# Two attention layers and an MLP on one core: the MLP's normalisation moved behind the low parts, first fc1 tiles moved into the last attention slots, weight splits one slot earlier, block 0 normalised pair by pair

## The chip, the core and the metric

The kernel runs on one core of a Trainium2 chip. The metric is the device time of the whole program in microseconds. The engines are TensorE (PE in the rows; PEld are its weight loads), VectorE (DVE), ScalarE (ACT), GpSimd (POOL) and SyncE (SP), which here only issues DMAs.

## The reference

All arithmetic is fp32. `x` and `ctx` are 64 x 64 x 256 (batch, token, feature), that is 4096 tokens of 256 features.

```
# layer 0, per batch: attention over the 256 features of 64 channels
Mn = Wn @ inorm(x) + bn ; Mm = Wm @ inorm(ctx) + bm ; Ml = Wl @ ctx + bl
A = softmax(Mn^T @ Mm) ; x = Wo @ (Ml @ A^T) + bo + x

# twice: cross attention, 16 heads of 128, 64 queries on 64 keys and one bias key
h = layer_norm(x) * scale + offset
q = h @ wq + bq ; k = [ctx @ wk + bk, bias_k] ; v = [ctx @ wv + bv, bias_v]
x = x + softmax(q @ k^T / sqrt(128)) @ v @ wo + bo

# MLP, 1024 hidden
h = layer_norm(x) * scale + offset
x = x + gelu(h @ w_fc1 + b_fc1) @ w_fc2 + b_fc2
```

## The kernel before

**Precision.** Large matmuls are made of three: each factor is split into a high part (ScalarE copies it to the short format, `..._hi`) and a low part (the difference, on VectorE or POOL, `..._lo`), and hi·hi, hi·lo and lo·hi are added up in PSUM.

**Stages.** A first stage works through 32 pairs of batches for layer 0 (`z_...` names), five to six microseconds each. Then 4096 tokens are 8 blocks of 512 for each attention layer, 16 blocks in all, and each block is 8 slots ("super slots", U = 0 to 127; u = U mod 8). A slot takes two of the block's four groups of 128 tokens for one group of four heads. Last come 8 MLP blocks of 512 tokens: fc1 makes 8 tiles of 128 hidden features (`m_fc1`, L1135), ScalarE applies GELU (L669) and makes the high part `g_hi` (L673), VectorE the low part `g_lo` (L907), and fc2 (`m_fc2`, matmuls in L1149) contracts them.

**Order in a slot.** `projections(U)` names the projection tiles of the next group of heads and where they stand: `first` before the transposes of the probabilities, `middle` before the product with v, `end` behind it. On TensorE a slot is: logits (L1063), output of the slot before (L1079), `first`, transposes (L1097), `middle`, values (L1115), `end`. The tiles go to the two PSUM banks `ps_pr` in turn, as `bank_plan` works out. There are no projections left for slots 126 and 127. VectorE and ScalarE have their own fixed order with waits on semaphores: maximum, subtraction (L837), exponential (L623), sum, scaling to `p_sb` (L852), copies of the transposes to `pt_sb` (ScalarE L628 and VectorE L865), high and low part of the context (L638, L871).

**Weights.** A group of a weight matrix is split when it is first needed: ScalarE makes the high part (`split_high`, L565), POOL the low part (`split_low`, L480); `SPLITS` says in which slot. `BIAS_ROWS` places the small products W of wo with the value biases (L1023). The low part of wo's group waits for its W. The fc1 and fc2 weights stand in wq's place and are split in slots 122, 124, 126 and 127.

**Normalisation and turning.** Block g+1 is normalised by VectorE while block g is worked on: statistics (`ln_stats`), `rstd` on POOL (`rstd_of`, `m_rstd` L484 and L486), scaling and a transpose of 32 x 32 squares; SP then stores the squares turned (four DMAs) and loads the block with features on the partitions. For block 0 all this is done during layer 0, statistics in pair 18 and normalisation in pair 22.

**MLP order.** VectorE's order for block b:

```python
for j in range(FT):
    e.wait_ge(S.m_ghi, b * FT + (j + 1))
    e.tensor_tensor(g_lo[:, j, :], ...)            # L907
    if j == 1 and b + 2 < BLOCKS: m_stats(b + 2)       # L880, L884
    if j == 4 and b + 2 < BLOCKS: m_normalise(b + 2)   # L890, L894
```

POOL's order is: add `b_fc2` to the residual of block b (L519, once its load is in), then `rstd` of block b+2. SP's order is: load of block b+2, store of the result of b-1, load of the residual (both in `x_st`), then the turned store and load of block b+1 (`m_turn`).

Of the kernel before, what the change touches and what calls it, by code (L numbers as in the profile page):

```python
# [60 lines left out]
BIAS_ROWS = {1: 1, 3: 2, 5: 3, 61: 4, 63: 5, 65: 6, 67: 7}  # L61
# [18 lines left out]
PROLOGUE = ([("Q", n) for n in range(HG)] + [("K", 0), ("V", 0), ("K", 1), ("K", 2), ("V", 1), ("K", 3)]  # L80
            + [("V", 2), ("V", 3), ("W", 0)])


def bank_plan():

    seq = list(PROLOGUE)
    for U in range(LAST):
        for part in projections(U):
            seq += part
    return {use: (n % 2, seq[n - 2] if n > 1 else None) for n, use in enumerate(seq)}, seq[-2:]  # L90


PLAN, PLAN_END = bank_plan()


PROLOGUE_SPLITS = {("Q", 0): ("k", 0), ("Q", 1): ("v", 0), ("V", 0): ("k", 1), ("V", 1): ("v", 1)}
SPLITS = {0: [("k", 2), ("o", 0)], 1: [("v", 2)], 2: [("k", 3), ("o", 1)], 3: [("v", 3)], 4: [("o", 2)], 6: [("o", 3)],
# [3 lines left out]

# [5 lines left out]
class Space:  # L107
# [5 lines left out]
    def put(self, name, shape, dtype=F32, at=None):  # L113
# [3 lines left out]
        if at is None:  # L117
            at = self.at
            self.at += (size + 31) // 32 * 32
# [5 lines left out]
def build(nc, x, ctx, ctx_t, zw, zb, weights, rows, bo, b2, out):  # L125
    base = (nc.sbuf_base + 31) // 32 * 32
# [100 lines left out]
    x_ld ct_ld res_ld x_st_ok st_done mv_done eps_done rs_done xn_done xt_done xt_st xt_ld  # L227
# [22 lines left out]
    def evac_of(use):  # L250

        kind, idx = use
        return {"Q": S.q_ev, "K": S.k_ev, "V": S.v_ev, "W": S.w_ev, "R": S.prm_ok}[kind], idx + 1
# [5 lines left out]
    with nc.Block() as block:  # L259
# [3 lines left out]
        def _(e):  # L263
# [40 lines left out]
            for i in range(ZPAIRS):  # L304
# [5 lines left out]
                if i == 25:  # L310
                    turn(0)
# [54 lines left out]
            def m_turn(b):  # L366
                e.wait_ge(S.m_xt, b)
                for a in range(P // 32):
                    e.dma_start(by_square[b + m0, a], m_st[b % 2][32 * a:32 * a + 32].rearrange("f p (b t) -> f p b t", t=32)).then_inc(S.m_xt_st, 16)
                e.wait_ge(S.m_xt_st, b * (P // 32) * 16)  # L370
                e.dma_start(m_t[b % 2][:], by_feature[b + m0]).then_inc(S.m_xt_ld, 16)

            for g in range(ALL):
# [21 lines left out]
                if g + 1 == ALL:  # L395
                    m_turn(1)
# [16 lines left out]
            m_turn(2)  # L413

            def m_residual(b):
# [5 lines left out]
            for b in range(1, BLOCKS):  # L421
# [3 lines left out]
                m_residual(b)  # L425
# [786 lines left out]
```

## Time and profile before

| | |
|---|---|
| median of 3 runs | 2357.41 us (2357.32 to 2359.21) |
| profiled execution | 2357.61 us, its span 2355.8 us, mean TensorE clock 0.989 |
| TensorE busy | 2292.1 us, 97% |
| VectorE, ScalarE, POOL busy | 1424.9 us (60%), 993.0 us (42%), 282.4 us (12%) |
| DMA | 105.82 MB, mean 45 GB/s |

The span goes from the first to the last instruction. Busy shares are of the span. The clock is the share of full speed that TensorE was granted. Where a row names a releaser, `[4.05 <-DVE g_lo L907]`, the engine was idle so long before the instruction, and that is what it waited for. Fc1 of MLP block 1 starts at 2160.79 us of the span, that of block 6 at 2306.25 and that of block 7 at 2329.27.

### The profile page before, as it was taken

What the parts mean: (1) busy time and instruction counts of PE and PEld (TensorE: products, weight loads), DVE (VectorE), ACT (ScalarE), POOL (GpSimd) and SP (SyncE); (2) the same over time, 40 slices, a digit from 0 to 9 for tenths busy, and PEclk for the clock granted to TensorE, in tenths of its full rate; (3) what the DMA queues carried; (4) which work ended last, traced back from release to release, by engine and by line L of the source; (5) the groups of instructions that cost most, each with busy time, mean ns of one, the idle gap of its engine ahead of it and who ended that gap; (6) DMA issues with size and microseconds to landing.
All of it is one profiled execution on the core that took longest, in us unless ns stands there. A gap on an engine that the chain in (4) does not pass through costs nothing.

```text
span 2355.8 us, 40812 instructions
## 1 busy us (share of the span) xinstructions
PE 2292.1 (97%) x16715; PEld 1960.4 (83%) x16715; DVE 1424.9 (60%) x3019; ACT 993.0 (42%) x1729; POOL 282.4 (12%) x341
## 2 busy tenths in 40 slices
PE   8998999999999999999999999999999999997889
PEld 6776888888888888888888888888888888886778
DVE  7996556565656565656665656565656565665443
ACT  6775343434343434343534343434343434335444
POOL 4443110000000000001321000000000000011110
PEclk9999999999999999999999999999999999999999
DMA  5331001010101010103120101010101010212331
GB/s 178 119 83 36 19 10 45 10 46 10 46 10 46 10 45 10 46 29 108 64 55 10 46 10 43 13 40 15 44 12 41 15 38 18 55 56 78 92 91 54
DMA packets 169124, 105.82 MB, mean 45 GB/s; under 512 B 104525, under 2 KB 154091, under 8 KB 168939
## 3 DMA queue, kind: packets, MB, share of 16 engines
q1 hardware_dynamic: 168938, 103.21, 15.4%
q8 instruction: 134, 2.20, 0.4%
q14 instruction: 52, 0.42, 0.1%
HBM read 73.83 MB, written 29.36 MB: 44 GB/s over the span
## 4 chain that ended last, share of the span: by engine, by line
PE 89%; DVE 3%; issue 3%; DMA 2%; POOL 2%; ACT 1%; SPq 0%; POOLq 0%; ACTq 0%
PE ps_pr L982 45%; PE ps_o L1079 15%; PE ps_c L1115 9%; PE ps_l L1063 5%; PE ps_o L1149 4%; PE ps_l L954 3%; PE ps_l L1097 2%; PE ps_o L974 1%; PE ps_c L964 1%; DMA x_st<-x_scratch 1%; POOL x_st L519 1%; DMA out<-x_st 1%; PE ps_pr L943 1%; PE ps_pr L939 1%; PE ps_pr L946 1%
## 5 line engine op out<-in xcount | busy, mean ns | idle before, releaser
L871 DVE TENSOR_TENSOR cx_lo<-ps_c,cx_hi 128x512 fp32r<-128x512 f32 x256 | 177.0, 691 | 297.2 <-ACT cx_hi L638 297.2
L623 ACT ACTIVATE s_sb<-s_sb 128x520 f32<-128x520 f32 x128 | 81.8, 639 | 579.7 <-DVE s_sb L837 579.7
L579 ACT ACTIVATE q_sb<-ps_pr,prm 128x512 f32<-128x512 f32 x256 | 176.3, 689 | 350.6 <-PE ps_pr L982 350.5
L1079 PE MATMUL ps_o<-w_hi_o,cx_hi 128*128 128x256 f32 x1024 | 300.4, 293 | 5.5 <-POOL w_lo_o L480 5.5
L1079 PE MATMUL ps_o<-w_lo_o,cx_hi 128*128 128x256 f32 x1024 | 287.3, 281 | 0.0
L1079 PE MATMUL ps_o<-w_hi_o,cx_lo 128*128 128x256 f32 x1024 | 287.0, 280 | 0.0
L865 DVE COPY pt_sb<-ps_l 64x512 f32<-64x512 f32 x128 | 88.9, 695 | 308.0 <-PE ps_l L1097 308.0
L1115 PEld LDWEIGHTS ps_c<-pt_sb,v_sb 128*128 128x128 f32 x2048 | 249.4, 192 | 13.2 <-ACT pt_sb L628 1.7
L982 PE MATMUL ps_pr<-h_hi,w_hi_q 128*128 128x512 f32 x640 | 254.3, 397 | 0.8 <-DVE h_lo L743 0.8
L982 PE MATMUL ps_pr<-h_lo,w_hi_q 128*128 128x512 f32 x640 | 254.1, 397 | 0.0
L982 PE MATMUL ps_pr<-h_hi,w_lo_q 128*128 128x512 f32 x640 | 254.0, 397 | 0.0
L1115 PE MATMUL ps_c<-pt_sb,v_sb 128*128 128x128 f32 x2048 | 250.7, 276 | 1.7 <-ACT pt_sb L628 1.2
L583 ACT ACTIVATE k_sb<-ps_pr,prm 128x512 f32<-128x512 f32 x256 | 176.1, 688 | 177.4 <-PE ps_pr L982 177.4
L982 PE MATMUL ps_pr<-c_hi,w_hi_k 128*128 128x512 f32 x512 | 213.1, 416 | 0.0
L982 PE MATMUL ps_pr<-w_hi_v,c_hi 128*128 128x512 f32 x512 | 212.7, 415 | 0.0
L1079 PEld LDWEIGHTS ps_o<-w_hi_o,cx_hi 128*128 128x128 f32 x1024 | 193.7, 189 | 14.5 <-POOL w_lo_o L480 6.1
L982 PE MATMUL ps_pr<-c_hi,w_lo_k 128*128 128x512 f32 x512 | 202.0, 395 | 0.0
L982 PE MATMUL ps_pr<-c_lo,w_hi_k 128*128 128x512 f32 x512 | 201.6, 394 | 0.0
L982 PE MATMUL ps_pr<-w_lo_v,c_hi 128*128 128x512 f32 x512 | 201.3, 393 | 0.0
L982 PE MATMUL ps_pr<-w_hi_v,c_lo 128*128 128x512 f32 x512 | 201.1, 393 | 0.0
L1079 PEld LDWEIGHTS ps_o<-w_lo_o,cx_hi 128*128 128x128 f32 x1024 | 194.0, 189 | 0.0
L1079 PEld LDWEIGHTS ps_o<-w_hi_o,cx_lo 128*128 128x128 f32 x1024 | 193.9, 189 | 0.0
(149 smaller groups left out, 4238.5 us busy)
## 6 DMA issues: line engine op xcount, KB each, us to landing
x_st<-x_scratch SPq DMA_DIRECT2D x41, 512.0 KB, 3.9
x_turned<-x_st SPq DMA_DIRECT2D x68, 128.0 KB, 3.3
x_t<-x_turned SPq DMA_DIRECT2D x17, 512.0 KB, 3.6
ct_st<-ctx_t SPq DMA_DIRECT2D x16, 512.0 KB, 4.9
x_scratch<-x_st SPq DMA_DIRECT2D x16, 512.0 KB, 2.9
w_raw_q<-weights SPq DMA_DIRECT2D x12, 512.0 KB, 4.3
z_x<-x SPq DMA_DIRECT2D x32, 128.0 KB, 2.3
z_s<-ctx SPq DMA_DIRECT2D x32, 128.0 KB, 2.2
```

The lines of the kernel that those rows point to most:

```text
L579: e.activation(q_sb[:, place(idx), :], ps_pr[bank][:], ACT.Identity, bias=parameter(0, layer)[:, head:head + 1]).then_inc(S.q_ev, 1)
L583: e.activation(k_sb[:, place(idx), :, 0:Q], ps_pr[bank][:].rearrange("p (a c) -> p a c", c=Q), ACT.Identity, bias=parameter(1, layer)[:, h ...
L623: e.activation(s_sb[:], s_sb[:], ACT.Exp, scale=SCALE).then_inc(S.exp_done, 1)
L865: e.tensor_copy(pt_sb[64:128, :, 1::2, :], ps_l[64:128, 0, :].rearrange("p (i b t) -> p i b t", i=4, b=2)).then_inc(S.pt_hi, 1)
L871: e.tensor_tensor(cx_lo[:, i, :], ps_c[i][:], cx_hi[:, i, :].bitcast(F32), ALU.subtract).then_inc(S.cxlo_done, 1)
L954: ins = e.matmul(ps_l[:, b, 256 * tc:256 * tc + 256], z_mn[:, b, P * tc:P * tc + P], z_mm[:], start=True, stop=True)
L982: ins = e.matmul(dst, a, b, start=(n == 0), stop=(n == len(terms) - 1))
L1063: ins = e.matmul(ps_l[64 * b:64 * b + 64, i, KEYS * j:KEYS * j + KEYS], q_sb[:, at, t:t + Q], k_sb[:, at, 2 * (p0 + i) + b, :], start=True ...
L1079: ins = e.matmul(ps_o[ph][:, D * i:D * i + D], a[:, i, col], b[:, hg, D * hh:D * hh + D], start=(hg == 0 and i == 0 and hh == 0 and n == 0 ...
L1097: ins = e.transpose(ps_l[:, 0, P * i:P * i + P], p_sb[:, 2 * i:2 * i + 2, :].rearrange("p a c -> p (a c)"), ident[:])
L1115: ins = e.matmul(ps_c[i][:, o:o + P], v_sb[:, p0 + i, o:o + K], pt_sb[:, 2 * i + j, blocks, :], start=True, stop=True)
L1149: ins = e.matmul(ps_o[p // 2][:, D * (p % 2):D * (p % 2) + D], g[:, j, t], w, start=(j == 0 and n == 0), stop=(j == FT - 1 and n == 2))
```

## The change

1. **MLP normalisation.** `m_stats(b+2)` now follows all eight `g_lo` and the low part of h; `m_normalise(b+2)` stands between the two additions of the result. SP's `m_turn` is split in `m_turn_out` and `m_turn_in`; the turned store of block b+1 is issued ahead of the result's store, the turned load behind the residual's load.
2. **First MLP tiles in the last slots.** The eight fc1 tiles of block 0 are a new kind "F" in `projections`: four in slot 126 and four in slot 127. GELU and `g_hi` on ScalarE and `g_lo` on VectorE are in the slots' `evac`.
3. **Weight splits.** o0 is split at the end of the prologue, o1, o2 and o3 in slots 1, 3 and 5 in place of 2, 4 and 6; the W products move from slots 1, 3, 5 to 0, 2, 4 and W0 forward in the prologue. The high parts of wq's groups are made in pairs 10, 14, 18 and 22 of layer 0 in place of 28 to 31, that of the context in pair 26 in place of 31.
4. **Block 0.** Its statistics are taken pair by pair (four pieces of 128 tokens) in pairs 14 to 17, aggregated in 19, scaled in 22 to 25 and transposed in 23 to 26; `rstd` moves from 20 to 22 on POOL, the turned store from 25 to 28 on SP.
5. **Addresses.** SBUF buffers are placed at multiples of 64 bytes, before at multiples of 32.

```diff
-BIAS_ROWS = {1: 1, 3: 2, 5: 3, 61: 4, 63: 5, 65: 6, 67: 7}
+BIAS_ROWS = {0: 1, 2: 2, 4: 3, 61: 4, 63: 5, 65: 6, 67: 7}
...
+    elif U == LAST - 2:
+        first, middle, end = [("F", 0), ("F", 1)], [("F", 2)], [("F", 3)]
+    elif U == LAST - 1:
+        first, middle, end = [("F", 4), ("F", 5)], [("F", 6)], [("F", 7)]
...
-PROLOGUE = ([("Q", n) for n in range(HG)] + [("K", 0), ("V", 0), ("K", 1), ("K", 2), ("V", 1), ("K", 3)]
-            + [("V", 2), ("V", 3), ("W", 0)])
+PROLOGUE = ([("Q", n) for n in range(HG)] + [("K", 0), ("V", 0), ("W", 0), ("K", 1), ("K", 2), ("V", 1), ("K", 3)]
+            + [("V", 2), ("V", 3)])
...
-SPLITS = {0: [("k", 2), ("o", 0)], 1: [("v", 2)], 2: [("k", 3), ("o", 1)], 3: [("v", 3)], 4: [("o", 2)], 6: [("o", 3)],
+PROLOGUE_SPLITS = {("Q", 0): ("k", 0), ("Q", 1): ("v", 0), ("V", 0): ("k", 1), ("V", 1): ("v", 1), ("K", 3): ("o", 0)}
+SPLITS = {0: [("k", 2)], 1: [("v", 2), ("o", 1)], 2: [("k", 3)], 3: [("v", 3), ("o", 2)], 5: [("o", 3)],
...
+Q_SPLITS = (10, 14, 18, 22)
...
-            self.at += (size + 31) // 32 * 32
+            self.at += (size + 63) // 64 * 64
...
-                if i == 25:
+                if i == 28:
                     turn(0)
...
-            m_turn(2)
...
+            for b in range(1, BLOCKS):
+                if b + 2 < BLOCKS:
+                    e.wait_ge(S.m_xraw, b)
+                    m_load(b + 2)
+                if b + 1 < BLOCKS:
+                    m_turn_out(b + 1)
                 e.wait_ge(S.m_out, b * 2)
                 e.dma_start(tok(ob[b - 1]), x_st[:]).then_inc(S.m_sto, 16)
                 e.wait_ge(S.m_sto, b * 16)
                 e.dma_start(x_st[:], tok(scr[b + m0])).then_inc(S.m_rld, 16)
...
+                if b + 1 < BLOCKS:
+                    m_turn_in(b + 1)
...
-                if i == 20:
+                if i == 22:
                     rstd_of(0)
...
+            split_low("o", 0, 0)
...
+                elif kind == "F":
+                    gelu(0, idx, bank)
...
+            def gelu(b, j, bank):
+                n = b * FT + j
+                e.wait_ge(S.m_fc1, n + 1)
+                e.wait_ge(S.prm_ok, LAYERS + 1)
+                ge(e, S.m_glo, n - 3)
+                e.activation(g_raw[:, j % 4, :], ps_pr[bank][:], ACT.Gelu, bias=prm[:, LAYERS % 2, j:j + 1]).then_inc(S.m_gelu, 1)
+                e.wait_ge(S.m_gelu, n + 1)
+                if b > 0 and j == 0:
+                    e.wait_ge(S.m_fc2, b * 2)
+                e.activation(g_hi[:, j, :], g_raw[:, j % 4, :], ACT.Copy).then_inc(S.m_ghi, 1)
...
-                if i >= ZPAIRS - GROUPS:
-                    split_high("q", i - (ZPAIRS - GROUPS), 0)
-                if i == ZPAIRS - 1:
+                if i in Q_SPLITS:
+                    split_high("q", Q_SPLITS.index(i), 0)
+                if i == 26:
                     context_high(0)
...
+                if 14 <= i < 14 + PAIRS:
+                    first_stats(i - 14)
+                if i == 19:
+                    first_aggregate()
+                if 22 <= i < 22 + PAIRS:
+                    first_normalise(i - 22)
+                if 23 <= i < 23 + PAIRS:
+                    first_turn(i - 23)
...
+                for use in first:
+                    evac(use)
                 e.wait_ge(S.t_done, U + 1)
...
+                for use in middle:
+                    evac(use)
...
             for b in range(BLOCKS):
-                for j in range(FT):
-                    e.wait_ge(S.m_ghi, b * FT + (j + 1))
-                    e.tensor_tensor(g_lo[:, j, :], g_raw[:, j % 4, :], g_hi[:, j, :].bitcast(F32), ALU.subtract).then_inc(S.m_glo, 1)
-                    if j == 1 and b + 2 < BLOCKS:
-                        m_stats(b + 2)
-                    if j == 4 and b + 2 < BLOCKS:
-                        m_normalise(b + 2)
+                if b > 0:
+                    for j in range(FT):
+                        gelu_low(b, j)
                 if b + 1 < BLOCKS:
                     m_xlo(b + 1)
+                if b + 2 < BLOCKS:
+                    m_stats(b + 2)
                 e.wait_ge(S.m_res, b + 1)
                 for i in range(2):
                     e.wait_ge(S.m_fc2, b * 2 + (i + 1))
                     dst = x_st[:, 2 * i:2 * i + 2, :].rearrange("p a d -> p (a d)")
                     e.tensor_tensor(dst, ps_o[i][:], dst, ALU.add).then_inc(S.m_out, 1)
+                    if i == 0 and b + 2 < BLOCKS:
+                        m_normalise(b + 2)
```

## Rows read from the trace of the kernel before

**Rows 1.** Busy time by stretch: bounds, length, us busy per engine, clock, DMA.

```profile
105.16:141.00 35.84, 32.32 (x192) 24.78 (x192) 34.10 (x104) 24.57 (x79) 15.07 (x21) 1.00 0.23 67
146.36:178.48 32.12, 31.89 (x192) 24.82 (x193) 29.93 (x91) 25.41 (x80) 13.82 (x19) 1.00 0.35 91
178.48:198.57 20.09, 12.99 (x72) 8.72 (x73) 15.22 (x29) 14.26 (x35) 9.89 (x6) 0.92 0.06 20
231.47:252.20 20.73, 18.20 (x121) 14.93 (x121) 10.90 (x28) 6.00 (x9) 7.58 (x7) 0.92 0.00 1
364.56:379.24 14.68, 14.68 (x114) 12.68 (x113) 9.63 (x25) 5.06 (x8) 1.66 (x4) 1.00 0.00 1
2105.83:2160.79 54.96, 42.94 (x330) 39.28 (x329) 26.06 (x51) 22.58 (x33) 8.37 (x5) 0.91 0.26 79
2160.79:2306.25 145.46, 125.17 (x723) 112.71 (x721) 66.96 (x120) 65.16 (x95) 20.93 (x15) 0.91 0.32 87
2306.25:2329.27 23.02, 22.95 (x147) 20.45 (x145) 9.47 (x11) 13.04 (x19) 2.50 (x1) 1.00 0.14 46
```

**Rows 2.** TensorE's waits: total us, times, longest.

```profile
PE ps_o L1149 <- DVE g_lo L907: 27.1, 6, 6.8
PE ps_o L1079 <- POOL w_lo_o L480: 5.5, 4, 2.5
```

**Rows 3.** Groups of instructions with their shapes: busy us, mean ns.

```profile
L669 ACT ACTIVATE g_raw<-ps_pr,prm 128x512 f32<-128x512 f32 x64 | 44.0, 688 | 107.9 <-PE ps_pr L982 105.4
L673 ACT ACTIVATE g_hi<-g_raw 128x512 fp32r<-128x512 f32 x64 | 40.5, 632 | 2.0
L1023 PE MATMUL ps_pr<-w_raw_o,lmat 128*17 128x256 f32 x64 | 15.2, 380 | 0.0
L982 PE MATMUL ps_pr<-c_lo,w_hi_k 128*128 128x512 f32 x512 | 201.6, 394 | 0.0
L982 PE MATMUL ps_pr<-w_lo_v,c_hi 128*128 128x512 f32 x512 | 201.3, 393 | 0.0
```

**Rows 4.** Instructions on `g_lo` in the MLP: duration min/median/max in ns.

```profile
L907 DVE TENSOR_TENSOR g_lo<-g_raw,g_hi x59: 648/689/2231, 2146.9 to 2342.0; 128x512 fp32r<-128x512 f32 x59
```

**Rows 5.** Timeline of MLP block 5: start, duration, engine, instruction, idle before.

```profile
2281.76 1.40 DVE L880 BATCH_NORM_STATS2 st<-kv_st 128x6 f32<-128x256 f32 x4
...
2284.57 2.43 POOL L519 TENSOR_TENSOR x_st<-x_st,b_bc 128x1024 f32<-128x1024 f32 x1 [24.31 <-DMA x_st<-x_scratch]
...
2288.80 1.38 DVE L890 TENSOR_SCALAR kv_st<-kv_st,mv,rstd 128x256 f32<-128x256 f32 x4 [1.24 <-POOL rstd L486]
...
2291.39 1.85 DVE L907 TENSOR_TENSOR g_lo<-g_raw,g_hi 128x512 fp32r<-128x512 f32 x3
```

**Rows 6.** Timeline of MLP block 6, before its fc2.

```profile
2313.89 2.50 POOL L519 TENSOR_TENSOR x_st<-x_st,b_bc 128x1024 f32<-128x1024 f32 x1 [25.12 <-DMA x_st<-x_scratch]
...
2314.83 3.49 DVE L907 TENSOR_TENSOR g_lo<-g_raw,g_hi 128x512 fp32r<-128x512 f32 x3 [0.71 <-ACT g_hi L673]
...
2317.68 0.36 PE L1149 MATMUL ps_o<-w_hi_q,g_hi 128*128 128x256 f32 x1
```

**Rows 7.** DMA issues from 2140 us on: KB each, median us to landing.

```profile
out<-x_st SPq DMA_DIRECT2D x7, 512.0 KB, 2.9
x_st<-x_scratch SPq DMA_DIRECT2D x7, 512.0 KB, 3.8
```

**Rows 8.** Timeline of slots 126 and 127 and the start of GELU.

```profile
2109.86 0.64 ACT L623 ACTIVATE s_sb<-s_sb 128x520 f32<-128x520 f32 x1 [3.61 <-DVE s_sb L837]
...
2112.60 0.66 PE L1097 MATMUL ps_l<-ident,p_sb 128*128 128x128 f32 x4 [2.63 <-DVE p_sb L852]
...
2128.84 1.28 ACT L669 ACT_TABLE_LOAD   x1
2130.14 0.69 ACT L669 ACTIVATE g_raw<-ps_pr,prm 128x512 f32<-128x512 f32 x1
```

**Rows 9.** Timeline of VectorE in pair 30 of layer 0.

```profile
180.45 2.71 DVE L708 TENSOR_SCALAR z_p<-z_p,z_rc 128x256 f32<-128x256 f32 x2
```

More of the change, by code:

```diff
@@ L419, in m_residual @@
                 e.dma_start(x_st[:], tok(scr[b + m0])).then_inc(S.m_rld, 16)
-            for b in range(1, BLOCKS):
-                if b + 2 < BLOCKS:
-                    e.wait_ge(S.m_xraw, b)
-                    m_load(b + 2)
-                m_residual(b)
-                if b + 2 < BLOCKS:
-                    m_turn(b + 2)
+                if b + 1 < BLOCKS:
+                    m_turn_in(b + 1)
             for i in range(2):
@@ L660, in m_xhi @@
                 e.activation(h_hi[:], h_raw[:], ACT.Copy).then_inc(S.m_xhi, 1)
-            e.wait_ge(S.prm_ok, LAYERS + 1)
-            for b in range(BLOCKS):
-                if b > 0:
-                    m_xhi(b)
+            for b in range(1, BLOCKS):
+                m_xhi(b)
                 for j in range(FT):
-                    e.wait_ge(S.m_fc1, b * FT + (j + 1))
-                    ge(e, S.m_glo, b * FT + (j - 3))
-                    e.activation(g_raw[:, j % 4, :], ps_pr[j % 2][:], ACT.Gelu, bias=prm[:, LAYERS % 2, j:j + 1]).then_inc(S.m_gelu, 1)
-                    e.wait_ge(S.m_gelu, b * FT + (j + 1))
-                    if b > 0 and j == 0:
-                        e.wait_ge(S.m_fc2, b * 2)
-                    e.activation(g_hi[:, j, :], g_raw[:, j % 4, :], ACT.Copy).then_inc(S.m_ghi, 1)
+                    gelu(b, j, j % 2)
         @block.vector
@@ L736, in ln_normalise, with first_stats, first_aggregate, first_normalise @@
                 ins.then_inc(S.xn_done, 1)
-                e.wait_ge(S.xn_done, g + 1)
+                e.wait_ge(S.xn_done, g)
                 flat = x_st[:].rearrange("p a d -> p (a d)")
                 e.transpose(flat, flat).then_inc(S.xt_done, 1)
+            def first_stats(p):
+                e.wait_ge(S.x_ld, 16)
+                ins = e.bn_stats(st6[:, p, :], x_st[:, p, :])
+                if p == PAIRS - 1:
+                    ins.then_inc(S.st_done, 1)
+            def first_aggregate():
+                e.wait_ge(S.st_done, 1)
+                for p in range(PAIRS):
+                    ins = e.bn_aggr(mv[:, p, :], st6[:, p, :])
+                ins.then_inc(S.mv_done, 1)
+            def first_normalise(p):
+                e.wait_ge(S.rs_done, 1)
+                e.tensor_scalar(x_st[:, p, :], x_st[:, p, :], mv[:, p, 0:1], rstd[:, p:p + 1], ALU.subtract, ALU.mult).then_inc(S.xn0_done, 1)
+            def first_turn(p):
+                e.wait_ge(S.xn0_done, p + 1)
+                ins = e.transpose(x_st[:, p, :], x_st[:, p, :])
+                if p == PAIRS - 1:
+                    ins.then_inc(S.xt_done, 1)
             def x_low(g):
@@ L815, in _ @@
                 evac(use)
-                if use in PROLOGUE_SPLITS:
+                if use in PROLOGUE_SPLITS and PROLOGUE_SPLITS[use][0] != "o":
                     split_low(*PROLOGUE_SPLITS[use], 0)
@@ L1014, in project @@
                                 for c in range(DC)]).then_inc(S.v_mm, 1)
+                elif kind == "F":
+                    e.wait_ge(S.x_ev, ALL + 1)
+                    e.wait_ge(S.wq_ok, LAYERS * GROUPS + (idx // HG + 1))
+                    m_fc1(0, idx, bank)
                 elif kind == "R":
@@ L1025, in project, with m_fc1 @@
                     ins.then_inc(S.w_mm, 1)
+            def m_fc1(b, j, bank):
+                three(ps_pr[bank][:], [(cols("q", c, j), (h_hi[:, c, :], h_lo[:, c, :])) for c in range(DC)]).then_inc(S.m_fc1, 1)
             z_project_x(0)
@@ L1133, in _ @@
                     project(use)
-            def m_fc1(b, j):
-                if b == 0 and j < 2:
-                    e.wait_ge(*evac_of(PLAN_END[j]))
-                else:
-                    e.wait_ge(S.m_gelu, b * FT + (j - 1))
-                if b > 0 and j == 0:
-                    e.wait_ge(S.m_xlo, b)
-                three(ps_pr[j % 2][:], [(cols("q", c, j), (h_hi[:, c, :], h_lo[:, c, :])) for c in range(DC)]).then_inc(S.m_fc1, 1)
             def m_fc2(b, p, tiles):
@@ L1161, in _ @@
             for b in range(BLOCKS):
-                for j in range(2 if b == 0 else 0, FT):
-                    m_fc1(b, j)
+                if b > 0:
+                    e.wait_ge(S.m_xlo, b)
+                    for j in range(FT):
+                        e.wait_ge(S.m_gelu, b * FT + (j - 1))
+                        m_fc1(b, j, j % 2)
                 if b == 0:
```

32 lines of the change are left out of this document (15 added, 17 removed).

## Prediction

> **What bounds the kernel now.** I read the page first: TensorE has the largest share of busy time by far, in nearly every slice. So a change of order can give back only its idle time and what its clock loses after it. Then I cut the span into stretches and compared each with an undisturbed one [rows 1]. An attention slot in the steady part takes 14.68 us, with TensorE busy for all of it at clock 1.00. The MLP blocks 1 to 5 take 145.46 us, 29.1 each, at clock 0.91, while block 6 takes 23.02 us at clock 1.00: it is the same work, and the only block but the last whose stretch holds no normalisation of a later block. The last two attention slots with MLP block 0 take 54.96 us, of which TensorE is busy for 42.94. At the other end, a slot that waits for low parts of wo takes 20.73 us at 0.92. The list of TensorE's waits names the two causes: g_lo for 27.1 us in 6 waits and w_lo_o for 5.5 us in 4 [rows 2]. In the order of time one sees how the first comes about [rows 5]: the residual is added on POOL once its transfer is in (2284.57 to 2287.0), `rstd` stands behind it, so VectorE begins to normalise the next block at 2288.80; three g_lo are queued behind that until 2291.39, and TensorE, which wants the sixth, idles for 4.06 us in such a block (27.1 less the longest, 6.8, over five).
>
> **MLP blocks 1 to 6.** The change takes statistics and normalisation out from between the g_lo. Then blocks 1 to 5 should each cost what block 6 costs, 5 x 23.02 = 115.10 us, which is 30.36 less. The moved instructions (four statistics of 1.40 us together and four aggregates, taken as 0.4; normalisation and turn 2.6 by the distance from 2288.80 to 2291.39 [rows 5]) now run while fc2 runs, for 11.6 us (23.02 less eight fc1 tiles and 0.23 of wait; a tile is taken as 1.40 us, since from fc1's start at 2306.25 to fc2 at 2317.68 [rows 6] it is 11.43, and 0.23 of that is the wait below), in which VectorE otherwise has h_lo and two additions. VectorE is busy for 9.47 of 23.02 us in block 6 [rows 1]; with the moved 4.4 us it has room. The second addition of a block stands behind the normalisation, and only fc2 of the next block, 11 us later, waits for it.
>
> The cover is thinner on SP's queue. Its order is now: four turned stores of block b+1, then the store of the result, then the load of the residual, then the turned load. I put fc2's start at 0. The normalised block is turned at about 11.1 (h_lo, statistics, the first addition at 6.9, normalisation to 9.8, turn), the four stores leave until 14 to 15, the result is stored until 18 and the residual loaded until about 22, by 2.9 and 3.8 us for the two transfers [rows 7]. POOL's addition of 2.4 us then falls on the start of the next fc2 at 23.0. What that does is seen in block 6: POOL adds from 2313.89 to 2316.39, and the three g_lo from 2314.83 take 3.49 us, though one takes 0.69 [rows 4, 6]. So a g_lo stands still while POOL works on two SBUF tensors. There fc2 loses 0.23 us (fc1's start 2306.25 plus 8 x 1.40 against 2317.68). An addition that begins 1 us later holds the sixth, seventh or eighth g_lo, of which fc2 needs the sixth at once and the last two 2.2 and 2.5 us later; I get 0.4 to 1.2 us a block. I take 0.5 more than block 6 shows, for six blocks: 3.0 us. The turned load lands at about 23, ScalarE reads it at 24.5 and fc1 needs it at 34.5, so it is hidden. Sum for the MLP blocks: 30.4 - 3.0 = 27.4 us less. The bounds are 30.4 and, with 1.3 us a block, 22.
>
> **Last two slots and MLP block 0.** From the logits of slot 126 to fc1 of block 1 it is 54.96 us [rows 1]. The work alone: a slot without its six projection tiles is 14.68 - 6 x 1.40 = 6.28, twice 12.6; the turned bias probabilities 0.5; the last output 2.8; finish 0.5; eight tiles of fc1 11.2; fc2 11.6. That is 39.2 us. The tiles fill the wait of 2.63 us [rows 8] and the smaller ones in these slots. New waits come with them. ScalarE handles a tile in 0.69 + 0.63 us and VectorE adds 0.69 [rows 3, 4], both ahead of the copies of pt_sb, and GELU needs its own table: one load of 1.28 us stands in the trace [rows 8]. In slot 126 I count on ScalarE: exponential until 2110.5, table load until 2111.8, two tiles until 2114.5, pt_sb until 2115.1; VectorE's half of pt_sb ends at 2116.0, and TensorE, which has one tile as cover, is through with it at 2114.7: 1.3 us lost. In slot 127 the exponential loads its table back (hidden behind logits, output and two tiles), GELU loads again, and by the same count 0.8 us are lost. Then the high part of the last fc2 weights comes behind the eighth tile on ScalarE and its low part takes POOL 2.4 us: another 1.7 us before fc2. With 0.9 us for a fallen clock the stretch is 39.2 + 3.8 + 0.9 = 43.9, so 11.0 us less. The bounds are 15.8 (no stall) and 7 (the three table loads begin only when the tile is there: 3 x 1.3 more).
>
> GELU starts 1.30 us after its load [rows 8], with nothing more between them. The Trainium skill (ScalarE: Activation LUTs, section What ACT_TABLE_LOAD costs, and Table sets) says that exp and gelu lie in different sets, that a switch costs 1.28 us and a drain of about 1.38 us more, and that calls should be batched by set, which speaks against this change. Three switches in place of one with that drain on the path would make 4.1 us more, some 2311 us.
>
> **Weight splits moved.** o1, o2 and o3 are split one slot earlier, o0 behind the prologue, and the W products one slot (W0 some uses) earlier, at the same price of 15.2/8 = 1.90 us each [rows 3]. The two slots with the long waits lose 20.73 - 14.68 - 1.90 = 4.15 us each, wait and clock; the two short waits 0.5 us together. All low parts are then ready a slot before use, and ScalarE and POOL, idle for more than half of such a slot (busy 6.00 and 7.58 of 20.73 [rows 1]), take the second split. 8.8 us less, at worst 6.
>
> **The first layer and block 0's normalisation.** In 105.16 to 141.00 lie six pairs, which undisturbed take 32.12 us [rows 1]: 3.72 us go to the statistics and the normalisation in one piece. The two pieces are 1.8 and 2.6 us long by the MLP's rows [rows 5], 4.4 together, so a pair hides about 0.4 us of a piece. Spread out, a piece is 0.35 to 0.4 us and hidden, except in three pairs with a normalisation and a turn: 3 x 0.35. That saves 2.7 us. The stretch of the last two pairs (20.09 us, TensorE busy for 12.99) loses the splits of wq and c_hi on ScalarE ahead of x_high: 3.5 us less. Against this, POOL's low parts no longer wait for c_hi, so that five instead of one lie beside the last pairs. One held two z_p scalings, normally 0.6 us, for 2.71 us [rows 9]. Four more could each take up to 2.3 us, of which 2.1 are saved again at h_lo, which they hold now. I take 3.2 us net, so that 3.0 us remain; bounds 0 and 6.5. The later start of the turned store (pair 28) still leaves more than 10 us before x_high.
>
> **Addresses.** Behind s_sb all buffers move from odd multiples of 32 bytes to multiples of 64. A matmul that streams c_lo (moved) takes 394 ns and one that streams w_lo_v (placed before s_sb) 393 [rows 3]: I take nothing, 0.2 us either way.
>
> **Sum.** 27.4 + 11.0 + 8.8 + 3.0 = 50.2 us. The profiled execution has a span of 2355.8 and a time of 2357.61, 1.8 outside the span; new span 2305.6, time 2307.4. It stood 0.2 us above the median of the three runs, so 2307.2; I say 2307.
>
> **Rivals.** (A) The residual on POOL hits the sixth g_lo and fc2 in every block, with 2 us or more and a lower clock after it: 6 x 2 us more than taken, about 2319. For it speaks that a g_lo is held for the whole of POOL's instruction; against it, that the chain on SP has to end within one particular microsecond. (B) The table loads come on the path of slots 126 and 127: 4 us more, 2311; if the stalls there and the z_p contention are both at their worst, 2314. (C) Nothing of this shows, all waits are gone: 30.4 + 15.8 + 8.8 + 6.5 = 61.5 less, 2296; half-way is more credible, 2300. (D) Slower than before: SP's queue becomes the loop. Result store, residual load, POOL's addition and rstd, normalisation, turn and turned stores make a ring of about 2.9 + 3.8 + 2.4 + 1.7 + 2.6 + 0.7 + 3 = 17 us a block against 23. It decides from 23 us, and the kernel gets slower than before only when a block takes 29.1 + 22.8/6 = 33 us, that is when transfers behind the turned packets take 16 us longer. No transfer in this stretch comes near that. (E) The change does not remove the wait, because SP or VectorE still meets `rstd` late: blocks stay at 28 us, 2357.4 - 22.8 - 5 = 2330.
>
> **How the numbers follow.** Chances: my forecast with B (2300 to 2316) 0.76, A 0.10, C below 2300 0.06, E 0.05, D 0.02, 0.01 for the rest. The range 2299 to 2319 leaves out the far part of C, E and D. A measurement of this kernel can tell about 0.2% (4.7 us) from no change; faster 0.95, same 0.02, slower 0.03.
>
> **What the profile would show.** Right: no wait of fc2 for g_lo above 1.5 us, MLP blocks near 23.5 us at clock 1.00; no wait for w_lo_o; four table loads; a wait of about 1 us for pt_sb in slots 126 and 127 and one for w_lo_q ahead of the first fc2; DVE's z_p held by POOL in the last two pairs. Wrong: blocks of 25 us or more, normalisations that still begin late, or a first layer that ends later than 198.5 us.

## The result, and the profile after

The changed kernel takes 2297.34 us, the median of four runs (2295.79 to 2300.68); the kernel before, on the same chip, 2357.43. The ratio is 0.9745 with a 95% interval of 0.9728 to 0.9762: 60.1 us less, where 50.2 were forecast. It is faster, and just outside the range of 2299 to 2319. The profiled execution has a span of 2294.3 us, 61.5 less than before, at a clock of 0.999.

Busy time by stretch in the changed kernel: bounds, length, us busy with instructions per engine (TensorE, its weight loads, VectorE, ScalarE, POOL), granted clock, DMA share, GB/s.

```profile
175.76:196.81 21.05, 13.46 (x72) 9.23 (x73) 16.78 (x28) 10.97 (x31) 13.69 (x7) 0.92 0.14 44
359.40:374.00 14.60, 14.60 (x114) 12.73 (x113) 9.91 (x21) 5.04 (x9) 1.23 (x3) 1.00 0.01 2
2086.82:2130.07 43.25, 39.77 (x329) 36.26 (x329) 23.87 (x46) 24.67 (x35) 7.43 (x5) 1.00 0.23 77
2130.07:2219.76 89.69, 89.69 (x579) 82.12 (x578) 49.67 (x100) 52.66 (x76) 15.67 (x13) 1.00 0.42 118
2219.76:2267.84 48.08, 45.33 (x290) 41.03 (x289) 25.46 (x38) 26.21 (x38) 6.02 (x4) 1.00 0.33 88
```

They answer to [rows 1]. MLP blocks 1 to 4 (fourth row) take 22.42 us each, with TensorE busy throughout, where a block took 29.1 at clock 0.91; blocks 5 and 6 (fifth row) take 24.40 and 23.68. The third row is the last two slots with MLP block 0, 54.96 before. TensorE's waits (total us, times, longest), beside [rows 2]:

```profile
PE ps_c L1018 <- DVE z_p L725: 6.6, 6, 3.9
PE ps_o L1201 <- DVE g_lo L829: 3.1, 3, 1.7
PE ps_c L1176 <- issue: 2.5, 3, 1.3
PE ps_o L1201 <- POOL w_lo_q L491: 1.5, 1, 1.5
```

The 27.1 us for g_lo are 3.1, the 5.5 us for w_lo_o are gone. Cut at TensorE's marks, the 61.5 us come from these stretches:

| stretch | before | after | less | forecast |
|---|---|---|---|---|
| start to the logits of slot 0 | 219.51 | 215.84 | 3.7 | 3.0 |
| slots 0 to 7 | 129.91 | 120.82 | 9.1 | 8.8 |
| slots 8 to 125 | 1756.41 | 1750.16 | 6.25 | 0 |
| logits of slot 126 to fc1 of block 1 | 54.96 | 43.25 | 11.7 | 11.0 |
| MLP blocks 1 to 6 | 168.48 | 137.77 | 30.7 | 27.4 |
| last block | 26.53 | 26.46 | 0.1 | 0 |

So each stretch whose order was edited gave about what was forecast for it, and the largest surprise, 6.25 us, lies in slots whose instructions the change did not touch. Their products do differ. (Of the 3.7 us at the start, 0.9 is the first pair, 6.12 us for 7.01, which varies between traces of the same code.) Groups with their shapes, first before, then after; busy us, mean ns:

```profile
L1079 PE MATMUL ps_o<-w_lo_o,cx_hi 128*128 128x256 f32 x1024 | 287.3, 281 | 0.0
L982 PE MATMUL ps_pr<-h_lo,w_hi_q 128*128 128x512 f32 x640 | 254.1, 397 | 0.0
```

```profile
L1140 PE MATMUL ps_o<-w_lo_o,cx_hi 128*128 128x256 f32 x1024 | 289.6, 283 | 0.0
L1036 PE MATMUL ps_pr<-h_lo,w_hi_q 128*128 128x512 f32 x640 | 250.6, 392 | 0.0
```

A projection of 512 columns has become 5 ns shorter and an output product of 256 columns 2 ns longer. A product overlaps the next one, so the distance between starts shows it better: in steady slots 0.2336 us became 0.2293 for Q, and 0.1210 became 0.1245 for the output. A steady slot went from 14.67 to 14.62 us, and the eight fc1 tiles of a block from 11.2 to 10.91. The only edit that reaches these products is where their buffers start.

### The profile page after: what moved, and what is told of

It is laid out like the page before. It is cut to its first block, busy times and chain, and to the rows that moved or that the text cites. A ratio compares the mean times of both kernels' runs of the same rounds, so it can differ in the third digit from the quotient of the medians.

```text
span 2294.3 us, 40826 instructions
## 1 busy us (share of the span) xinstructions
PE 2263.8 (99%) x16715; PEld 1952.2 (85%) x16715; DVE 1423.9 (62%) x3022; ACT 996.2 (43%) x1731; POOL 280.4 (12%) x341
## 4 chain that ended last, share of the span: by engine, by line
PE 95%; DVE 3%; ACT 1%; issue 1%; POOL 0%; SPq 0%; DMA 0%; ACTq 0%; POOLq 0%
PE ps_pr L1036 49%; PE ps_o L1140 17%; PE ps_c L1176 10%; PE ps_l L1124 6%; PE ps_o L1201 4%; PE ps_l L1158 2%; PE ps_l L1008 2%; PE ps_o L1028 1%; PE ps_c L1018 1%; PE ps_pr L1081 1%; PE ps_pr L997 1%; PE ps_pr L993 1%; PE ps_pr L1000 1%; DVE z_p L725 0%; DVE g_lo L829 0%
## 5 line engine op out<-in xcount | busy, mean ns | idle before, releaser
L1036 PE MATMUL ps_pr<-h_hi,w_lo_q 128*128 128x512 f32 x640 | 249.0, 389 | 0.0
```

The lines of the kernel that those rows point to most:

```text
L1036: ins = e.matmul(dst, a, b, start=(n == 0), stop=(n == len(terms) - 1))
```

## Experiments: the layout

**Alignment alone.** The kernel before, with 64 in place of 32 in `Space.put` and `base`.

```diff
-            self.at += (size + 31) // 32 * 32
+            self.at += (size + 63) // 64 * 64
```

> The kernel before with one edit: buffers start at multiples of 64 bytes instead of 32, nothing else. Theory (addresses carry part of the gain): the 512-column projections start 0.2275 us after each other instead of 0.2333, the 256-column output products 0.1200 instead of 0.1167; a steady slot goes from 14.675 to 14.62 us, 128 slots and some 390 fc1 products give about -9 us, so 2348. Rival (alignment is nothing, as the prediction took it, and the shorter steady slots come from the edits of the schedule): 2357.4 within 0.2%, slots of 14.675.

Measured 2349.46 us (before 2358.0; ratio 0.9968, 0.9955 to 0.998), steady slots 14.62, output products 0.1242. The layout alone gives 8.5 us (the interval of the ratio allows 5 to 11).

**The changed kernel with the old layout.** The same edit the other way.

> The changed kernel with the buffers at multiples of 32 bytes as before, all its other edits kept. Theory (addresses): about 9 to 10 us above 2297.3, so 2306 to 2307, with steady slots of 14.675 us. Rival (schedule): 2297.3 within 0.2% (4.6 us), steady slots of 14.62.

Measured 2308.02 us (2303.16 to 2311.31), steady slots 14.67, Q products 0.2336. So some 10.7 us hang on it, and the forecast of 2307 was right for this kernel. Its trace shows that only part of them is the products' rate. The six MLP blocks, then TensorE's waits for g_lo:

```profile
2137.20:2279.72 142.52, 138.43 (x867) 123.38 (x866) 81.21 (x134) 78.33 (x114) 21.33 (x16) 1.00 0.39 104
PE ps_o L1201 <- DVE g_lo L829: 4.0, 5, 1.1
```

Against the changed kernel that is 4.75 us more in the MLP blocks, of which 1.7 are slower fc1 tiles (11.19 us a block for 10.91); the rest comes because POOL's addition now falls on low parts in each of the six blocks (23.24 to 24.02 us each). The slots 8 to 125 take 6.16 us more, slots 0 to 7 take 0.4 more, and the stretch from slot 126 to fc1 of block 1 takes 44.76 us for 43.25, at clock 0.96 for 1.00. The start was 0.9 us earlier.

**Which buffer?** Two layouts, each with two pads. A pad pushes on all that lies behind it: the first layout puts cx at +32 bytes and h and c at +64, the second h at +32 and c at +64, so neither moves one buffer alone.

```diff
+    sp.at += 32
     cx_hi, _ = sp.put("cx_hi", [P, 2, HG * P], F32R)
...
+    sp.at += 32
     shared_end = sp.at
```

> The changed kernel with the two context buffers cx_hi and cx_lo alone moved to 32 mod 64, every other buffer at a multiple of 64. Theory (an output product starts faster when its stationary operand begins at 32 mod 64, a projection faster when h and c begin at 0 mod 64): output products at 0.1167 us, projections still at 0.2275; where TensorE bounds the slot that is 24 x 0.0033 = 0.08 us a slot, 128 slots, about -10 us: 2287. Rival (the pitch hangs on something other than where cx begins, such as the distance between two operands): output products stay at 0.1200 and the time at 2297 within 0.2%.

```diff
+    sp.at += 32
     h_hi, _ = sp.put("h_hi", [P, DC, TOK], F32R)
...
+    sp.at += 32
     c_hi, _ = sp.put("c_hi", [P, DC, TOK], F32R)
```

> The changed kernel with h_hi and h_lo (with h_raw) alone moved to 32 mod 64; they are the streamed operand of Q and of fc1. Theory (the start of the streamed operand sets it): the Q products and fc1 go back to 0.2333 us, K and V stay at 0.2275; 2 Q heads of 6 products a slot x 0.0058 x 128 slots is +8.9 us, and 7 fc1 blocks of 48 products +1.9 us where TensorE bounds them: 2303 to 2308. Rival (it is c alone, or all of them together, that matters): Q stays at 0.2275 and the time at 2297 within 0.2%.

Measured 2300.4 and 2317.85 us. Neither theory stands. With cx moved the output products went only to 0.1234, but V rose to 0.2327 although c still began at 0 mod 64. With h moved the kernel lost 20.5 us, and V slowed too.

**A common shift, and shifts that keep the alignment.** First `base` 32 bytes later for all buffers, then 64 or 128 bytes ahead of h_hi alone (`sp.at += 64`, `+= 128`), then 64 ahead of cx_hi.

> The changed kernel with the first buffer begun 32 bytes later, so that every buffer lies at 32 mod 64 and no distance between two of them changes. Theory (a product runs slower when its two operands do not have the same start modulo 64, as before and in both mixed layouts): 512-column products at 0.229 us as in the changed kernel, 2297 within 0.2%. Rival (what counts is a start at a multiple of 64): the 512-column products go to 0.2336 us, steady slots to 14.67 us or more, 2306 or more.

> The changed kernel with h, c and everything behind them moved by 64 bytes, so that all starts stay at multiples of 64. It is the control of the run that moved h by 32. Theory (the start modulo 64): pitches and time unchanged, 2297 within 0.2%. Rival (distances between buffers, or a longer period than 64): a steady slot other than 14.62 us, as in the two mixed layouts (14.65 and 14.75).

> The changed kernel with h, c and everything behind them moved by 128 bytes. The move by 64 had made a steady slot 14.74 us and the kernel 2310.8 us, though every start stayed at a multiple of 64; the move of all buffers by 32 had changed nothing. Theory (what counts is the distance between the operands modulo 128): 2297 within 0.2%, slots of 14.62. Rival (a longer period, or any other move away from this layout): slots of 14.65 to 14.75, 2302 or more.

> The changed kernel with cx_hi, cx_lo, h, c and all behind them moved by 64 bytes, so that cx, h and c keep their distances to each other and lose those to the weights. Theory (the distance to the weights): projections slow as after the move of h and c alone, steady slots 14.70 us or more, 2307 or more. Rival (the distance between cx and h): slots of 14.62, 2297 within 0.2%.

**Only cx back to its old distance.** p_sb, cx_hi and cx_lo 32 bytes earlier, into the gap behind s_sb.

```diff
+    sp.at -= 32
     p_sb, _ = sp.put("p_sb", [P, 2 * HG, Q])
...
+    sp.at += 32
     shared_end = sp.at
```

> The changed kernel with p_sb, cx_hi and cx_lo alone begun 32 bytes earlier, as far from w_o as in the kernel before; h, c and all else stay where they are. Theory (each product goes by the distance of its own operands): output products at 0.1167 us as before, projections at 0.2275 as after; 24 x 0.0033 us a slot, 128 slots, 10 us less: 2287. Rival (the projections also hang on where cx lies, as the run with cx moved by +32 and h by +64 hints): projections slower than 0.2275 and 2297 or more.

All layouts together. Shifts are in bytes against the changed kernel; the weights stay, but in the row "all +32"; p_sb moves with cx in the two rows with cx at -32, and the buffers behind c (x_st, pt_sb, ident and others) move with c. The next four columns are the mean distance in us of successive starts in the groups of products, from 1000 to 1120 us of each trace. Distances above 0.3 us are left out (the first of 0.31 in a group of K or V products); the first one of the output's, 0.22, is in it. Then come a steady slot and the median time.

| layout: cx, h and c | Q | K | V | output | slot | us |
|---|---|---|---|---|---|---|
| changed kernel: 0, 0 | 0.2293 | 0.2285 | 0.2286 | 0.1245 | 14.62 | 2297.3 |
| before's layout: -32, -32 | 0.2336 | 0.2322 | 0.2322 | 0.1214 | 14.67 | 2308.0 |
| all +32 | 0.2291 | 0.2285 | 0.2287 | 0.1243 | 14.62 | 2295.5 |
| 0, +64 | 0.2330 | 0.2319 | 0.2330 | 0.1239 | 14.74 | 2310.8 |
| 0, +128 | 0.2330 | 0.2321 | 0.2316 | 0.1243 | 14.74 | 2312.5 |
| 0, h +32 and c +64 | 0.2335 | 0.2303 | 0.2332 | 0.1240 | 14.75 | 2317.9 |
| +32, +64 | 0.2300 | 0.2294 | 0.2327 | 0.1234 | 14.65 | 2300.4 |
| +64, +64 | 0.2294 | 0.2304 | 0.2335 | 0.1192 | 14.57 | 2310.4 |
| -32, 0 | 0.2293 | 0.2289 | 0.2276 | 0.1214 | 14.53 | 2288.6 |

Three things are shown. The alignment is not the cause: all starts at 32 mod 64 are as fast as all at 0, and a move by 64 or 128, which keeps it, costs 13 to 15 us. What counts is where the buffers lie to each other. And in the last row, with cx and p_sb alone at the distance from w_o that they had before, and h and c as after, each kind of product has the better of its two values. That gives 8.7 us by the medians, some 7.8 by the ratios to the kernel before (0.9712 against 0.9745).

What makes a distance good stays open. It isn't the distance to the weights modulo 128 (the row of +128 refutes it), nor that between cx and h (the row +64, +64 has slow V products); and Q has 0.2330 in one row and 0.2294 to 0.2300 in two others with the same place of h. Something besides the two operands takes part. The row +64, +64 has the fastest output products of all and is still slow for another reason: in the slot in which the next block's input is split, TensorE waits for h_lo.

```profile
PE ps_pr L1037 <- DVE h_lo L784: 10.5, 11, 1.0
```

The slot, and not the time, is the measure of a layout, since the time also holds how POOL's addition happens to fall and the clock. In the rows -32, -32; +64, +64; and -32, 0 the clock falls once between slot 126 and block 1 (0.96 over that stretch, 44.7 us for 43.25), and the six MLP blocks take 142.52, 143.14 and 141.88 us for 137.77.

## Experiments: the parts of the schedule

Each run undoes one part in the changed kernel, with its new layout. The executions of one kernel spread by up to 8 us, and two stretches differ between traces in which their code and layout are the same: the last two pairs with their tail take 18.70 or 21.05 us, the six MLP blocks 137.8 to 139.8. So a few microseconds between medians are read beside the stretch that was edited.

**The MLP loop's order.** In the DVE loop and in SP's:

```diff
-                if b + 2 < BLOCKS:
-                    m_stats(b + 2)
...
+                    if j == 1 and b + 2 < BLOCKS:
+                        m_stats(b + 2)
+                    if j == 4 and b + 2 < BLOCKS:
+                        m_normalise(b + 2)
```

> The changed kernel with the MLP loop's order of before alone put back: statistics after the second and normalisation after the fifth g_lo, the turned store and load of a block together behind the residual's load. Theory (the loop's new order carries the MLP part): TensorE waits for g_lo again in most of blocks 1 to 7; the MLP gives back 27.4 (my term) to 30.8 us (what the stretch lost, 1.9 of it by addresses), so 2324 to 2327. Rival (the g_lo waits went because the faster start or the addresses shifted POOL's addition against the low parts): under 10 us come back, 2307 or less.

Measured 2338.66 us, 41.3 more; TensorE waits 27.2 us for g_lo in 7 waits. The theory stands, and the excess over 30.8 has its own cause. Block 0 has no tiles in the loop any more, so in this kernel the normalisation of block 2 stands directly ahead of block 1's h_lo and waits for `rstd` behind the residual's load:

```profile
2130.90 1.38 DVE L946 TENSOR_SCALAR m_st<-m_st,mv,rstd 128x256 f32<-128x256 f32 x4 [10.77 <-POOL rstd L499]
...
2133.49 1.18 DVE L958 TENSOR_TENSOR h_lo<-h_raw,h_hi 128x1024 fp32r<-128x1024 f32 x1
```

TensorE loses 4.4 us for h_lo here and up to 9.2 in one wait for g_lo after it. The new MLP order and the tiles in the slots belong together: without the first, the second makes the start of block 1 late.

**The first tiles.** The `F` uses out of `projections`, block 0 back in the three MLP loops.

> The changed kernel with the eight first MLP tiles (products, GELU, low part) of block 0 back in the MLP loop instead of in the last two attention slots. Theory: the 11.0 us of my sum come back, since TensorE again stands idle beside the softmax of slots 126 and 127 and runs block 0's fc1 after them: 2308, range 2305 to 2311. Rival (the tiles in the slots cost as much as they hide, through four table loads and the second slot's waits of 1.30 and 0.69 us): 2300 or less.

Measured 2304.98 us (ratio 0.9778, 0.9764 to 0.9793), 7.7 more: less than 11.0, above the rival's 2300. The wait for p_sb is back at 5.5 us in 4 waits, against 1.8 in 2. The stretch from slot 126 to fc1 of block 1 takes 48.65 us against 43.25, so the tiles in the slots are worth 5.4 us there, not 11. The other 6.3 us of what this stretch lost come from the MLP's new order: the longest wait for g_lo before, 6.8 us, stood in block 0, inside this stretch, and is 0.8 us here. The six blocks behind it take 141.37 us for 137.77, as POOL's addition falls on low parts in all of them.

**The weight splits and bias rows.**

```diff
-BIAS_ROWS = {0: 1, 2: 2, 4: 3, 61: 4, 63: 5, 65: 6, 67: 7}
+BIAS_ROWS = {1: 1, 3: 2, 5: 3, 61: 4, 63: 5, 65: 6, 67: 7}
```

and SPLITS, PROLOGUE and PROLOGUE_SPLITS as before.

> The changed kernel with the weight splits and the bias rows of layer 0 back in the slots in which they stood before (w_o's first low part in slot 0, bias rows in slots 1, 3, 5). Theory: the waits for w_lo_o (5.5 us) and the uneven first slots come back, 8.8 us: 2306, range 2304 to 2308. Rival (the order of the splits alone removes half): 2302 or less.

Measured 2303.71 us, 6.4 more. The trace:

```profile
PE ps_o L1139 <- POOL w_lo_o L491: 5.7, 4, 2.6
```

Slots 0 to 7 take 127.87 against 120.82 us, so the slots give 7.05 back. From the second pair's logits to slot 0 it is 195.36 us here and 197.33 there, but the edit has no part in that. All of it lies in the last two pairs, which take 18.70 us here:

```profile
176.86:195.56 18.70, 12.29 (x73) 8.34 (x73) 17.36 (x28) 10.76 (x31) 13.97 (x7) 1.00 0.15 50
```

In the changed kernel's trace they take 21.05: TensorE waits 3.92 us for z_p, and then its clock falls to half for 3.4 us. Here no wait for z_p is longer than 2.1 us and the clock stays. The traces with the tiles back in the loop and with cx at +32 show 18.70 too.

**Block 0's normalisation.** Statistics in pair 18, normalisation in pair 22, the splits of wq in pairs 28 to 31.

> The changed kernel with block 0's normalisation in one piece (pairs 18 and 22), the four splits of w_q in the last four pairs and the context's high part behind the last one, as before. Theory: 3.0 (my term) to 3.7 us (the shift of the first slot's start) come back: 2300 to 2301. Rival A: the slots absorb it, 2297.3 within 0.1%. Rival B: with POOL's low parts then starting later, the 5.1 us of waits for z_p in the last pairs go and come back behind them: slower than 2301 by 2 us and more.

Measured 2301.63 us (2298.03 to 2304.24), 4.3 more. The start of slot 0 (216.65 against 215.84) hides it, since the first pair takes from 4.4 to 7.0 us in traces whose code is the same there. From the second pair's logits to slot 0 it is 199.89 against 197.33, 2.6 us more, and 200.16 in the kernel before. The medians alone do not tell the two kernels apart (ratio 0.9752 to 0.9781 against 0.9728 to 0.9762).

## Experiments: the waits that are left

**POOL's addition and the low parts.** In the changed kernel POOL's addition comes 21.5 us after the last, a block lasts 22.42: it moves forward against the block until it meets the low parts. Timeline of block 5:

```profile
2232.08 2.37 POOL L531 TENSOR_TENSOR x_st<-x_st,b_bc 128x1024 f32<-128x1024 f32 x1 [13.32 <-DMA x_st<-x_scratch]
...
2232.25 2.75 DVE L829 TENSOR_TENSOR g_lo<-g_raw,g_hi 128x512 fp32r<-128x512 f32 x1 [0.67 <-ACT g_hi L609]
```

A g_lo of 0.69 us takes 2.75 when it begins under POOL's 2.37. The edit:

```diff
             def m_residual(n):
                 e.wait_ge(S.m_rld, n * 16)
+                e.wait_ge(S.m_glo, n * FT)
```

> The changed kernel with one wait more on POOL: the addition of the output bias to a block's residual starts only after all eight low parts of that block. Theory (POOL's addition beside the low parts causes the 3.1 us of waits for g_lo in blocks 5 to 7): they go, blocks 5 and 6 take 22.4 us as blocks 1 to 4 do, 2294. Rival A (the addition then ends behind the first half of fc2 and holds back its sum and the normalisation): 2298 or more. Rival B (the waits have another cause): they stay, 2297.

Measured 2292.9 us (2292.58 to 2293.73), 4.4 less; in the traces the stretch from fc1 of block 1 to the end is 3.8 us shorter. No wait for g_lo is left, blocks 1 to 6 take 22.42 us each, and the addition stands behind the last low part, which ends at 2234.04:

```profile
2234.18 2.40 POOL L532 TENSOR_TENSOR x_st<-x_st,b_bc 128x1024 f32<-128x1024 f32 x1 [15.76 <-DVE g_lo L830]
```

**POOL's low parts beside the last pairs.** In the changed kernel:

```profile
177.69 2.34 POOL L491 TENSOR_TENSOR w_lo_q<-w_raw_q,w_hi_q 128x1024 fp32r<-128x1024 f32 x1
179.99 2.38 POOL L501 TENSOR_TENSOR c_lo<-ct_st,c_hi 128x1024 fp32r<-128x1024 f32 x1
...
177.72 4.80 DVE L725 TENSOR_SCALAR z_p<-z_p,z_rc 128x256 f32<-128x256 f32 x2
```

Each half of z_p, 0.35 us by itself, ends 0.15 us after one of these POOL instructions. The edit, in `context_low`:

```diff
+                if g == 0:
+                    e.wait_ge(S.x_ev, 1)
                 e.tensor_tensor(c_lo[:], ct_st[:], c_hi[:].bitcast(F32), ALU.subtract).then_inc(S.c_ok, 1)
```

> The changed kernel with one wait more on POOL: the low part of block 0's context, and w_q's low parts 1 to 3 behind it, start after VectorE's low part of h, so that they no longer run beside the last pairs of layer 0. Theory (POOL's two-input subtractions hold up VectorE's scaling of z_p: 2.34 and 2.38 us before the two halves of one pair): of the waits of 5.1 us for z_p in the last pairs half or more go, 2292 to 2295, and the pair from 177 us on takes 8.5 us or less instead of 10.93. Rival (the low parts then run beside the splits of w_k and w_v, which TensorE needs first): 2297 or more.

Measured 2296.89 us (2294.77 to 2300.59), no difference that can be told. In the trace the wait of 3.92 us is 1.82, the pair from 176.52 us lasts 7.39, the clock stays at 1.00 there, and from the second pair to slot 0 it is 194.66 against 197.33 us. So the mechanism is as worked out, but the gain is small: traces in which the changed kernel's pairs escape the fallen clock have 195.3 to 195.4 without this edit. For part comes back behind it: w_lo_v on VectorE takes 3.40 us beside POOL, where 1.23 is usual, and TensorE waits 1.65 us in the prologue.

**Copies ahead of tiles.** Slot 126 in the changed kernel, ScalarE then VectorE then TensorE:

```profile
2091.51 1.28 ACT L605 ACT_TABLE_LOAD   x1
2092.81 0.69 ACT L605 ACTIVATE g_raw<-ps_pr,prm 128x512 f32<-128x512 f32 x1
...
2095.30 0.57 ACT L653 ACTIVATE pt_sb<-ps_l 64x512 f32<-64x512 f32 x1
...
2096.15 0.69 DVE L917 COPY pt_sb<-ps_l 64x512 f32<-64x512 f32 x1
```

TensorE stands idle for 1.30 us ahead of the value products (no releaser is shown; they start 0.11 us after VectorE's copy ends), for 0.69 in slot 127, and for 1.48 on w_lo_q. The edit, on ScalarE and VectorE alike:

```diff
+                if U >= LAST - 2:
+                    first, middle = first[:1], first[1:] + middle
...
-122: [("q", 0)], 124: [("q", 1)], 126: [("q", 2)], 127: [("q", 3)]}
+122: [("q", 0)], 124: [("q", 1)], 125: [("q", 2)], 126: [("q", 3)]}
```

> The changed kernel with two edits in its last slots: ScalarE and VectorE copy pt_sb ahead of the second GELU tile and its low part in slots 126 and 127, and w_q's splits of groups 2 and 3 stand one slot earlier (125 and 126). Theory: the waits of 1.30 and 0.69 us before the value products go, and the 1.48 us before block 0's fc2: 2294, range 2293 to 2295.5. Rival (the tiles held back then hold up the third and fourth tile, whose banks they share, by as much): 2297 within 0.1%.

Measured 2294.23 us (2293.33 to 2300.3), 3.1 less; with the kernel before at 2355.5 beside it, the ratio of 0.9743 (0.9728 to 0.9757) does not differ from the changed kernel's 0.9745, so the gain is shown by the trace alone. The copies are done at 2094.74 and 2095.47, and the value products of slot 126 start 8.89 us after its logits instead of 10.13. The wait of 1.48 for w_lo_q is now one of 1.43 with no releaser shown, so of the three waits two went; from slot 126 to fc1 of block 1 it is 41.20 us instead of 43.25. The six MLP blocks give 0.9 of that back, where the addition meets the low parts once more.

**All together**, with cx at its old distance.

> The changed kernel with the four edits together: p_sb and cx 32 bytes earlier (alone 2288.6), POOL's addition behind all low parts of its block (alone 2292.9, 4.4 us less than the changed kernel), pt_sb ahead of the second tile and the w_q splits one slot earlier (alone 2294.2, 3.1 less), block 0's context low part behind h_lo (alone 2296.9, 0.4 less, though its first slot started 1.9 us earlier). Theory (they sit in different stretches and add): 2288.6 - 4.4 - 3.1 - 0.4 = 2280.7, down to 2279 if the last one counts in full. Rival (each shift of the start changes how POOL's and VectorE's work meet, and part of it is lost): 2285 or more.

Measured 2277.07 us (2274.68 to 2279.75), ratio 0.966 (0.9647 to 0.9673): 20 us below the changed kernel, 3.4% below the one before, and below the theory's 2279 to 2280.7. A steady slot takes 14.53 us, and no wait for g_lo is left. The single effects add up to 16.7 us; the run gives 20.3. One reason shows in the traces: with cx moved alone, TensorE waited 6.0 us for g_lo in 6 waits, against 3.1, which the later addition takes away as well. The context's low part adds nothing here either: from the second pair's logits to slot 0 it is 196.93 us.

## Why the prediction was off by ten microseconds

**The step that failed: "Addresses".** I took nothing, 0.2 us either way, since a product that streams c_lo (moved) took 394 ns and one that streams w_lo_v (not moved) 393 [rows 3]. Both rows compare products each of which has one operand in front of s_sb and one behind it; the distance between the two sides is what changed, and no row of one layout can show its effect. It is worth 8.5 us on the kernel before and 10.7 on the changed one. Between the traces of the changed kernel with the two layouts, some 8.3 us are the products' rate: 6.2 in the slots from 8 to 125, 1.7 in the fc1 tiles of six blocks (0.29 each), 0.4 in the first slots. Another 3.0 us come from where POOL's addition falls in the MLP blocks and 1.5 from the last slots at a fallen clock; part of these two may be chance, since both vary between traces. With the old layout every other term comes near: the first layer gives 4.6 us (forecast 3.0; 2.6 of it is a first pair of 4.39 us for 7.01, which is chance), slots 0 to 7 8.7 (8.8), the last slots with block 0 10.2 (11.0), the six MLP blocks 26.0 (27.4), slots 8 to 125 0.1 (0), together 49.6 against 50.2.

**MLP blocks: right.** Forecast 27.4, measured 30.7, and 26.0 with the old layout. The ring on SP does run shorter than the block, and the addition did hold whole low parts, as worked out. With the old layout it meets them in all six blocks, as forecast; in the changed kernel only in blocks 5 to 7, so TensorE waits 3.1 us in three waits. Which blocks it meets hangs on a microsecond or two, so that this term came out larger is in part luck. With the wait taken away (2292.9) the blocks reach their floor. Rival A did not happen: no trace of this order loses 2 us in every block, and the clock stays at 1.00 in them.

**Last two slots: right as a stretch.** 43.25 us against 43.9 worked out, though the tiles carry only 5.4 us of the 11.7, and most of the rest is block 0's wait of 6.8 us for g_lo, which went with the MLP's order; the waits of 1.30 and 0.69 us for pt_sb and 1.48 for w_lo_q stood at 1.3, 0.8 and 1.7. Four table loads are in the trace, one followed by its GELU 1.30 us after it began, and with the order of copies mended slots and block take 41.20 us with the same loads. Rival B (2311) failed: no drain of 1.38 us on top of the 1.28, which the Trainium skill (ScalarE: Activation LUTs, What ACT_TABLE_LOAD costs) counts for a switch, shows in this trace. The 0.9 us for a fallen clock were not due in the changed kernel, whose clock stays at 1.00; with the old layout it falls once, and the stretch takes 44.76 us.

**Weight splits: right.** 9.1 against 8.8, of which 0.4 is layout, and 7.05 in the slots when undone alone.

**First layer: right in sum, by other terms.** The spread pieces are hidden in pairs 14 to 19 but cost 0.49 us in each of three pairs, as forecast (0.35). The contention with POOL was taken at 3.2 us net; the last two pairs with their tail take 21.05 us for 20.09, so it ate the 3.5 saved on ScalarE and 1.0 more. Of that, 2.35 us are not fixed by the code: other traces of it take 18.70, with a wait for z_p of 2.1 us at most and no fall of the clock. The prologue behind it, 19.03 us from the first Q product to slot 0, is 1.9 us shorter than before: the wait of 0.8 us for h_lo is gone, and the clock in it is 1.00 for 0.92. With the context's low part later it is 20.95 us again, at clock 1.00, with a wait of 1.65.

**Rival C** ("all waits are gone", 2296, half-way 2300) has the right number for a wrong reason: the waits that it did away with are still there.

## What to carry to other kernels

Before the start of any buffer moves, time the alignment edit by itself, and afterwards try a few distances between the buffers of the most frequent products: here 32 bytes were worth about 9 us of 2300, as much as a part of the schedule. While POOL worked on two SBUF tensors, VectorE's instructions from SBUF to SBUF (g_lo, the scaling of z_p) did not end before it: put such a POOL instruction behind a signal that says VectorE is through, not where it happens to fall. And undo the parts one by one in the new kernel: the MLP's order costs 41 us there, not 31, and the tiles 5.4 in their stretch, not 11, because the parts lean on each other.

## What the runs showed of the hardware

- The rate of TensorE's products depends on how the buffers lie to each other in SBUF: 0.2276 to 0.2336 us from one 512-column product to the next, 0.1192 to 0.1245 for 256 columns, at the same granted clock of 1.00. A common shift of 32 bytes changed nothing. The rule behind it was not found.
- VectorE's scaling of 128x256 f32 from SBUF to SBUF, 0.35 us by itself, took 2.4 each when POOL subtracted two SBUF tensors (2.34 and 2.38 us); VectorE's reductions and copies out of PSUM in the same stretch kept their 0.69 and 0.68 us.
- A load of the activation table costs ScalarE 1.28 us, and the GELU starts 0.02 us after it ends.
- TensorE's granted clock fell from full speed to half (2.4 to 1.2 GHz) for 3.4 us after a wait of 3.92 us in the last two pairs, which took 21.05 us. In three traces with the same code, whose waits for z_p there were at most 2.1 us, it did not fall, and the pairs took 18.70 us.
